# A gather-and-sum graph layer on one core: 24 gather slots for 16, sums of an iteration in one PSUM bank, one-hots made two iterations ahead

## The diff under test

Six things change. The gathered messages go round six groups of slots (24 slots) in place of four, so group n waits for group n - 6 to be summed. The four sums of an iteration lie side by side in one PSUM bank, and iterations alternate between two banks; a sum waits for the additions of the iteration two before. The one-hots have a second buffer and are made for iteration j + 2 when a group of iteration j is summed. VectorE adds all four sums of an iteration after the last of them, then combines the accumulator of tile j - 1 with its self loops (before: tile j - 2, at the beginning of the iteration) and finishes tile j - 2. The early edges are transposed, multiplied and summed in three successive iterations, with one bank for the transposes and the sum. The last iteration has an order of its own, in which each group is added as it comes. The diff, cut:

```diff
@@ -43,6 +43,7 @@
 assert NI == NT - KE
 MAIN = HR * R
 NG, GC = 4, 4
+RING = 6
 CT = NG * GC
 HALF_ROW = GC * P
 ET = -(-(E - MAIN) // P)
@@ -106,9 +106,10 @@
 assert NB * XB == NT - 1 and NB == 12


-AGG = (0, 1, 2)
+SUM_PS = (0, 1)
 LIN_PS, FIN_XT_PS = (3, 6), (5, 7)
-E_XT_PS, E_MSG_PS = 5, (6, 7)
+E_PS, E_MSG_PS = 2, (6, 7)
+E_SUM_AT, TURN_AT = 2 * P, T * P
 SETUP_BANKS, LATE_BANKS = (0, 5), (2, 3)
 PEELED = 4
 MSG_PS, XT_PS = 1, (6, 7)
...
         key_t = sb("key_t", [P, HR, HC])

         work = sb("work", [P, max(CT * T * WIN, 4 * XB * D)])
-        hot = work[:, 0:CT * T * WIN].rearrange("p (c k) -> p c k", k=T * WIN)
+        hots = [whole.rearrange("p (c k) -> p c k", k=T * WIN)
+                for whole in (work[:, 0:CT * T * WIN], first_src[:, 0:CT * T * WIN].bitcast(F32))]
...
-        msg = tab[:, :, :, :].rearrange("p a j c -> p (a j c)")[:, 0:CT * D].rearrange("p (c d) -> p c d", d=D)
+        msg = tab[:, :, :, :].rearrange("p a j c -> p (a j c)")[:, 0:RING * GC * D].rearrange(
+            "p (c d) -> p c d", d=D)
         we_raw = sb("we_raw", [P, T, D])
@@ -284,17 +288,34 @@

         block = ctx.enter_context(nc.Block())

+        def early_adds(j):
+
+            return max(0, min(j - 1, NE))
+
         def sums_ahead(j, g=0):

-            return NG * j + g + min(j if g >= BEHIND else max(j - 1, 0), NE)
+            return NG * j + g + early_adds(j)

         def early_ahead(i):
-            return sums_ahead(i + 1, BEHIND) - 1
+            return sums_ahead(i + 2) - 1

         ALL_SUMS = NG * NI + NE

-        def sums_bank(nth):
-            return ps[:, AGG[nth % len(AGG)], 0:T * WIN]
+        def sums_at(j, g):
+
+            if j < NI - 1:
+                bank, col = SUM_PS[j % 2], g * T * WIN
+            else:
+                bank, col = (SUM_PS[j % 2], E_PS, SUM_PS[1 - j % 2], SUM_PS[j % 2])[g], 0
+            return ps[:, bank, col:col + T * WIN]
+
+        early_at = ps[:, E_PS, E_SUM_AT:E_SUM_AT + T * WIN]
+
+        def free_before(j, g):
+
+            if j < NI - 1:
+                return sums_ahead(j - 2, NG) if j > 1 else 0
+            return (sums_ahead(j - 2, NG), ALL_SUMS - NG * 2, sums_ahead(j - 1, NG), sums_ahead(j, 1))[g]

         def hold(engine):
@@ -518,12 +542,13 @@

             for j in range(NI):
                 for g in range(NG):
-                    if j > 0:
-                        pool.wait_ge(group_summed, NG * (j - 1) + g + 1)
-                    for slot in range(GC * g, GC * g + GC):
-                        last = NG * GC * j + slot == NI * CT - 1
-                        gather(slot, idx_t[:, 2 * j + slot // HC, slot % HC:slot % HC + 1],
-                               last_gathered if last else gathered[g])
+                    n = NG * j + g
+                    if n >= RING:
+                        pool.wait_ge(group_summed, n - RING + 1)
+                    for c in range(GC * g, GC * g + GC):
+                        last = GC * n + c % GC == NI * CT - 1
+                        gather(n % RING * GC + c % GC, idx_t[:, 2 * j + c // HC, c % HC:c % HC + 1],
+                               last_gathered if last else gathered[n % RING])

             pool.wait_ge(ctl_set, 1)
@@ -664,18 +693,21 @@
                 if extra is not None:
                     mask_selfs(ORDER[extra], 1)
                     finish_x(extra, 1, first=extra == 0)
+                if fin:
+                    mask_selfs(j - 1)
                 if early:
                     early_copy(j)
+                if last:
+                    finish_sd(j - 2)
                 if fin:
-                    mask_selfs(j - 1)
-                    finish_x(j - 1, first=isinstance(j, int) and j == 1)
-                if j > 1:
-                    finish_sd(j - 2)
+                    finish_x(j - 1, first=j == 1)
                 if extra is not None:
                     finish_sd(extra, 1)
                 if last:
                     finish_sd(j - 1)
                     finish_sd(KE, 1)
+                elif j > 1:
+                    finish_sd(j - 2)

             act.wait_ge(consts_set, 1)
             iteration(0, True, False)
@@ -923,22 +955,21 @@
                 n, first = GC, GC * (g % 2)
                 keys = key_t[:, at(2 * j + g // 2), first:first + n].rearrange("p a c -> p (a c)").rearrange(
                     "p (c o) -> p c o", o=1)
-                dve.tensor_tensor(hot[:, n * g:n * g + n, :], keys.broadcast_to((P, n, T * WIN)),
+                dve.tensor_tensor(hots[j % 2][:, n * g:n * g + n, :], keys.broadcast_to((P, n, T * WIN)),
                                   iota_ps.rearrange("p (o c) -> p o c", o=1).broadcast_to((P, n, T * WIN)),
                                   ALU.is_equal).then_inc(hot_ready, 1)

-            def add_sums(nth, base):
+            def add_sums(nth, sums, base):

                 cols = acc[:, :, bass.ds(base, WIN)]
                 dve.wait_ge(added, nth)
-                dve.tensor_tensor(cols, sums_bank(nth).rearrange("p (t c) -> p t c", t=T), cols, ALU.add
-                                  ).then_inc(added, 1)
+                dve.tensor_tensor(cols, sums.rearrange("p (t c) -> p t c", t=T), cols, ALU.add).then_inc(added, 1)

             def first_rows():
@@ -986,8 +1016,9 @@

             def early_add(i, base):

-                dve.wait_ge(e_summed, i + 1)
-                add_sums(early_ahead(i), base)
+                dve.wait_ge(e_placed, i + 3)
+                dve.wait_ge(e_copied, min(i + 3, NE))
+                add_sums(early_ahead(i), early_at, base)

@@ -1031,63 +1064,76 @@
                                   ps[:, FIN_XT_PS[z], 0:T * P].rearrange("p (t n) -> p t n", n=P)[:, :, 0:n], ALU.add
                                   ).then_inc(stage_acc[z], 1)

-            def iteration(j, fin=True, extra=None, more=True):
-                bases_of = load_bases(j, 0 < j <= NE)
-                if j > 1:
-                    finish_acc(j - 2, j - 2, 0, sums_ahead(j))
+            def iteration(j, extra=None):
+                last = j == NI - 1
+                bases_of = load_bases(j, 1 < j <= NE + 1)
+
+                def add_group(g):
+                    add_sums(sums_ahead(j, g), sums_at(j, g), bases_of[g])
+
                 for g in range(NG):
                     dve.wait_ge(group_summed, NG * j + g + 1)
-                    if more:
-                        one_hot(j + 1, g)
-                    if g == 0 and j > 1:
-                        dve.wait_ge(stage_acc[0], j - 1)
-                    if g == FIN + 1 and not more:
-                        dve.wait_ge(stage_acc[0], j)
-                    if g == FIN and extra is not None:
-                        dve.wait_ge(stage_acc[1], extra + 1)
-                    add_sums(sums_ahead(j, g), bases_of[g])
-                    if g == 1 and 0 < j <= NE:
-                        early_add(j - 1, bases_of[NG])
-                    if g == 1 and j < NE:
-                        early_hot(j)
-                    if g == (FIN if more else 1) and j > 1:
-                        finish_h(j - 2, j - 2)
-                    if g == (FIN + 1 if more else FIN) and j > 1:
-                        finish_y(j - 2, j - 2)
-                    if g == FIN + 1 and j < NE:
-                        early_select(j)
-                    if g == 1 and extra is not None:
-                        finish_acc(ORDER[extra], extra, 1, sums_ahead(j, g) + 1)
-                    if g == FIN and not more:
-                        finish_acc(j - 1, j - 1, 0, sums_ahead(j, g) + 1)
-                if not more:
+                    if j + 2 < NI:
+                        one_hot(j + 2, g)
+                    if g == 0 and j > 2:
+                        finish_y(j - 3, j - 3)
+                    if g == 1:
+                        if j > 1:
+                            dve.wait_ge(stage_acc[0], j - 1)
+                        if 1 < j <= NE + 1:
+                            early_add(j - 2, bases_of[NG])
+                        if extra is not None:
+                            finish_acc(ORDER[extra], extra, 1, sums_ahead(j))
+                    if g == FIN and 0 < j <= NE:
+                        early_hot(j - 1)
+                        early_select(j - 1)
+                    if last:
+                        if g == FIN + 1:
+                            dve.wait_ge(stage_acc[0], j)
+                        add_group(g)
+                        if g == 0:
+                            dve.wait_ge(fin_y[0], j - 2)
+                            finish_h(j - 2, j - 2)
+                        if g == FIN:
+                            finish_acc(j - 1, j - 1, 0, sums_ahead(j, g) + 1)
+                            finish_y(j - 2, j - 2)
+                if last:
                     finish_acc(ORDER[KE], KE, 1, ALL_SUMS)
-                if extra is not None:
-                    finish(ORDER[extra], extra, 1)
-                if not more:
                     dve.wait_ge(fin_y[0], j - 1)
```

(203 more changed lines are left out.)

22 lines of the change are left out of this document (10 added, 12 removed).

## The computation

```python
src = node_feature[edge_src]
parts = [relu(node_feature)]
for t in range(3):
    msg = relu(src @ W_e[t].T + b_e[t])
    msg = where((edge_type == t)[:, None], msg, 0)
    parts.append(segment_sum(msg, edge_dst, num_segments=N))
agg = concatenate(parts, axis=1)
for t in range(3):
    o = agg @ W_n[t].T + b_n[t]
    updated = where((node_type == t)[:, None], o, updated)
layer = updated + node_feature
out = layernorm(x + layer)          # without scale and shift
```

## Where the time went without the edit

| | before |
|---|---|
| median of 3 runs | 1161.7 us (1159.03 to 1161.74) |
| profiled execution | 1158.22 us, span 1156.3 us |
| GpSimd busy | 755.5 us (65%) |
| TensorE busy (matmul) | 697.2 us (60%), mean granted clock 0.743 |
| VectorE busy | 504.6 us (44%) |
| ScalarE busy | 132.3 us (11%) |
| 900 to 1000 us of the span | TensorE 56.84, VectorE 32.01, GpSimd 65.82 us busy |
| 600 to 700 us of the span | TensorE 67.70, VectorE 42.30, GpSimd 66.76 us busy |

### Its profile

One profiled execution on the slowest core, in us unless ns is written; L12 is line 12 of the kernel. 1 busy time (PEld: TensorE's weight loads), 2 busy tenths in 40 slices (PEclk: granted clock), 3 DMA queues, 4 the chain that ended last, 5 costly groups with the idle time before them and its releaser, 6 DMA issues.

```text
span 1156.3 us, 9120 instructions
## 1 busy us (share of the span) xinstructions
PE 697.2 (60%) x2671; PEld 475.4 (41%) x2671; DVE 504.6 (44%) x1187; ACT 132.3 (11%) x350; POOL 755.5 (65%) x808
## 2 busy tenths in 40 slices
PE   5572266575655555765676566657666755556736
PEld 3241154343443333443454444444444443334424
DVE  4498653453444333633543354345334522234404
ACT  2273001000100010010001000100010000011101
POOL 7677666666666666665666666656666666666662
PEclk9596567766888887677677767776777675779867
DMA  7475132122122121221221221212212222122110
GB/s 202 130 250 149 45 48 73 44 70 65 50 70 71 46 69 46 68 71 43 69 71 48 64 70 49 71 41 71 70 48 75 71 81 68 45 69 67 53 56 28
DMA packets 52797, 83.75 MB, mean 72 GB/s; under 512 B 15203, under 2 KB 34832, under 8 KB 52750
## 3 DMA queue, kind: packets, MB, share of 16 engines
q0 software_dynamic: 25312, 51.89, 16.1%
q1 hardware_dynamic: 24878, 27.41, 7.4%
q10 hardware_dynamic: 2560, 3.88, 1.2%
HBM read 70.32 MB, written 12.80 MB: 72 GB/s over the span
## 4 chain that ended last, share of the span: by engine, by line
another core or an unknown queue 42%; DVE 22%; PE 17%; issue 15%; ACT 1%; DVEq 1%; DMA 1%; SPq 0%; ACTq 0%
PE ps L1226 6%; DVE h L1003 4%; DVE acc L934 4%; PE ps L1267 4%; PE ps L1258 2%; PE ps L1259 2%; DVE work L926 2%; DVE tab L873 1%; DVE esel L978 1%; DVE emsg L974 1%; DVE ps L971 1%; DVE stage L1030 1%; DVE bnst L1006 1%; DMA dst_raw<-in_dst 1%
## 5 line engine op out<-in xcount | busy, mean ns | idle before, releaser
L511 POOL DMA_INDIRECT tab<-message_table,idx_t x720 | 679.4, 944 | 350.2 <-issue 202.9
L1226 PE MATMUL ps<-work,tab 128*128 128x126 f32 x1440 | 270.2, 349 | 168.6 <-DVE acc L934 150.0
L1226 PEld LDWEIGHTS ps<-work,tab 128*128 128x128 f32 x1440 | 258.0, 260 | 230.9 <-DVE acc L934 166.5
L926 DVE TENSOR_TENSOR work<-key_t,ps 128x504 f32<-128x504 f32 x180 | 120.6, 671 | 522.7 <-remote 412.6
L1267 PE MATMUL ps<-wn_t,stage 128*128 128x384 f32 x294 | 150.5, 636 | 69.9 <-DVE stage L1030 51.0
L1208 PE MATMUL ps<-we_t,xst 128*128 128x384 f32 x142 | 75.1, 618 | 76.7 <-issue 49.2
L1267 PEld LDWEIGHTS ps<-wn_t,stage 128*128 128x128 f32 x294 | 64.5, 249 | 104.0 <-DVE stage L1030 56.3
L1258 PE MATMUL ps<-bn_row,ones 1*128 1x384 f32 x98 | 64.3, 748 | 52.5 <-DVE mv L1008 37.7
L507 POOL DMA_INDIRECT xg<-in_x,esrc_t x67 | 70.1, 1046 | 29.1 <-issue 17.5
L934 DVE TENSOR_TENSOR acc<-ps,acc 128x126 f32 x216 | 61.3, 284 | 28.7 <-remote 9.7
L1259 PE MATMUL ps<-wn_t,stage 128*128 128x384 f32 x98 | 67.5, 785 | 0.0
(11 more groups left out here) (167 smaller groups left out, 512.7 us busy)
## 6 DMA issues: line engine op xcount, KB each, us to landing
tab<-message_table,idx_t POOLq DMA_INDIRECT x720
message_table<-tab SPq DMA_DIRECT2D x24, 384.0 KB
wn_raw<-message_table SPq DMA_DIRECT2D x22, 384.0 KB
xg<-in_x SPq DMA_DIRECT2D x11, 256.0 KB
work<-in_x ACTq DMA_DIRECT2D x10, 256.0 KB
out<-xg SPq DMA_DIRECT2D x10, 256.0 KB
xg<-in_x,esrc_t POOLq DMA_INDIRECT x67
wn_raw<-in_L_gnn_W_n ACTq DMA_DIRECT2D x1, 768.0 KB
```

The source lines that it names most:

```text
L511: pool.indirect_dma_start(msg[:, slot, :], None, table, bass.IndirectOffsetOnAxis(ap=rows, axis=0)).then_inc(signal, 16)
L926: dve.tensor_tensor(hot[:, n * g:n * g + n, :], keys.broadcast_to((P, n, T * WIN)), iota_ps.rearrange("p (o c) -> p o c", o=1).broadcast_t ...
L1226: ins = pe.matmul(sums_bank(nth), msg[:, GC * g + c, :], hot[:, GC * g + c, :], start=(c == 0), stop=(c == GC - 1))
```

## Measured

Change in run time: +0.82%.

| | before | after |
|---|---|---|
| median, same chip | 1160.22 us (10 runs, 1157.42 to 1161.74) | 1169.49 us (9 runs, 1168.06 to 1171.03) |
| ratio | | 1.0082, interval 1.0071 to 1.0093 |
| profiled execution | 1158.22 us, span 1156.3 us | 1170.83 us, span 1168.9 us |
| TensorE, VectorE, GpSimd busy | 697.2, 504.6, 755.5 us | 670.1, 518.8, 754.0 us |
| mean granted clock | 0.743 | 0.735 |

A forecast was written before the change was run, and what follows sets the result against it. GpSimd's gather issue was taken to bound the main loop, with slot waits on top; removing two thirds of 147.3 us of waits (98 us) from 1161.7 us gave about 1063 us, range 1025 to 1130 us.

The forecast's parts named there:

- GpSimd sets the pace at 1.25 us a gather, 20.0 us an iteration: Main loop: 16 gathers an iteration, each 944 ns plus about 0.30 us of issue, set the pace.
- The missing 2.9 us: Main loop: rest of the 22.9 us iteration, said to be GpSimd waiting for a group of slots to be summed.
- the slack of 10 us: Gathers running six groups ahead of the sums, not four: 30 us of issue against 20 us, over three times the stall.
- The floor of 1014 us: Whole kernel: 1161.7 us less all 147.3 us of slot waits, with the work behind the last gather unchanged.
- two thirds of 147.3 us as gain: Main loop: expected share of GpSimd's slot waits to go, 98 us, giving about 1063 us.
- The signal that frees the slots comes late for an unseen reason: Main loop: slot release reaches GpSimd long after the recorded matmuls; a reason given why not all the gain comes.
- Bunched work of VectorE would lengthen the loop, to 1180 us: Main loop: VectorE's bunched work with TensorE exceeds 22.9 us by 0.4 us in each of 45 iterations; slower had 0.11.

## Looking back

### Why the prediction was wrong

The main cause of the outcome is that the slots never set the pace: the gathers do, at about 1.43 us each. The change from 16 to 24 slots left the loop as it was: the two profiles have 1.429 and 1.426 us a gather over the whole of it. With a quarter of the gathers left out of the new kernel it took 919.0 us, 1.44 us a gather. With a third of TensorE's matmuls left out it took 1157.2 us (1.413 us a gather), and with half the rows of every gather left out 1170.5 us (1.425). What became longer is the end. With 24 slots the last 16 gathers go out without a pause, the sum that VectorE needs next is recorded by 1130.1 us but used only at 1139.1, and what depends on it runs behind the gathers, the first of it with TensorE at half clock: 34.0 us from the last gather's start to the end in place of 20.4. The old kernel with the 24 slots alone took 1169.4 us (ratio 1.0093); the new one with 16 slots took 1162.2 us (1.0017).

- *GpSimd sets the pace at 1.25 us a gather, 20.0 us an iteration.* The failed step. Right was that the gathers' side bounds the loop and that TensorE and VectorE are not short of throughput (with a quarter of the gathers left out the loop ran at 17.3 us an iteration with their work unchanged). But 1.25 us is how fast GpSimd issues, not how fast gathers can be sustained: that is 1.43 us, or 22.9 us an iteration, the whole of what the loop took. The page "Perfetto Trace Analysis" of the Trainium skill, section "Summary: the profiler window per engine type", says that the row of such a DMA lasts until its descriptors are made and that the data movement is hidden from it. The data wasn't what is missing here, though: the last gather's row ended at 1135.87 and its data had moved by about 1136.9, while VectorE went on only at 1139.1.
- *The missing 2.9 us are a wait for slots and go with more slack.* It is a wait for slots by its releaser, but not by its cause. It is 16 times the 0.18 us by which issue outruns the gathers, and the slack of 10 us for which it was to go changed nothing. The pause (beyond the 0.3 us of issue) was 2.9 us before and after; 2.3 us when an iteration had 12 gathers; 3.5 us when each gather was issued in 1.21 us; 4.0 us when runs were 24 gathers long. When each gather was held back to 1.44 us, all slot waits went, and the kernel still took 1170.4 us.
- *The floor of 1014 us, two thirds of 147.3 us as gain.* It subtracted a total of waits that are part of the pace. They measured 140.9 us after the change, and 0 with the gathers held back, with no gain in either. It also took the work behind the last gather to stay as it was; that grew by 13.6 us, and this growth is the loss.
- *The signal that frees the slots comes late for an unseen reason.* This was the warning, and it was set aside. What TensorE had recorded as done by 694 us had its effect at 703.5 to 703.7, for ScalarE and VectorE as for GpSimd, 2.8 to 3.0 us after the last gather had ended. With the gathers held back to 1.44 us the same signals came with a median of 0.04 us. So the lateness hung on the gathers issued in a row and not on TensorE's work, and more slots only allow more of them in a row.
- *Bunched work of VectorE would lengthen the loop, to 1180 us.* That the kernel would get slower was right as a possibility, and the mechanism wasn't: the loop became 2.2 us shorter. The new order with 16 slots cost 0.2%, with an interval that includes zero (0.9998 to 1.0035); in its profile the end was 24.8 us against 20.4, so a few us of the end may be its own.

What stays open is what a gather occupies for 1.43 us. Rows and bytes are ruled out by the run with half of them; a fixed cost of the instruction and one of its unchanged 32 or so packets are not told apart. No run had less work on VectorE. How gathers issued in a row hold up what TensorE reports isn't shown either, only that they do. And why the end gets longer is read from one profile of each kernel: 20.4 us with eight gathers behind the last pause and 28.0 with twelve in the old order, 24.8 with four and 34.0 with sixteen in the new one.

### What to carry to other kernels

Divide the whole loop by the number of instructions of the suspected engine before calling a wait stall time. If the pause grows with the run before it, it pays for that run, and more buffers only make the run longer; leave out a quarter of the instructions to see it. And look where a longer run stops at the end of the kernel: consumers that used to work during it then stand behind it.

### What the runs showed of the hardware that wasn't expected

- Gathers issued by GpSimd in a row can't be sustained at the pace of their rows: 1.25 us (128 rows) and 1.21 us (64 rows) of issue both ended at 1.43 us each over runs of 16. With 128 rows it was 1.445 us over runs of 12 (with 2.3 us of pause), 1.43 over 16 (2.9) and 1.424 over 24 (4.0), so the pause grows a little less than the run.
- While GpSimd issues faster than that, TensorE's completions can reach other engines 10 us and more after their recorded end (a sum ended at 1111.5 in the kernel before and was used at 1126.9 by a VectorE that had been idle for 7.6 us), and many within 0.3 us of each other, about 3 us after GpSimd stops. This holds when GpSimd stops for want of work as well: its last gather ended at 1135.87, VectorE resumed at 1139.12. At 1.44 us a gather the completion came 0.03 us after the recorded end.
- TensorE itself slows in that time: in the kernel after, matmuls of one sum, 0.27 to 0.57 us long, start at 718.57, 720.68, 722.77, 724.16, 724.86 and 726.26, with nothing recorded that they wait for.
- The first run of the loop fits less well. In the kernel before it has 24 gathers from 108.16 us with a restart at 142.75, which is 1.44 us each; after the change it is 36 gathers at 1.41 us, and with a third of TensorE's matmuls left out 48 at 1.35 us.
